# Attention in a four-layer network: one 128-column stationary for both parts of g, row sums on GpSimd, exponentials kept in PSUM

## The chip, the core and the metric

The kernel runs on one core of a Trainium2 chip. A core has a matrix engine (TensorE, PE in the rows; PEld is its weight load), VectorE (DVE), ScalarE (ACT), GpSimd (POOL) and a queue that issues transfers (SyncE, SP). They run side by side and meet at semaphores. The metric is the device time of one execution in microseconds (us), as the median of several runs.

## The reference

Four layers are applied to x of shape [8, 128, 64, 64]. The change touches the first one only, attention over the 4096 pixels of an image:

```python
theta, phi, g = [einsum('kc,bcn->bkn', w, xf) for w in (w_theta, w_phi, w_g)]   # 64 x 4096 each
attn = softmax(einsum('bkn,bkm->bnm', theta, phi), axis=-1)                     # 4096 x 4096
y = einsum('bnm,bkm->bkn', attn, g)
out = einsum('ck,bkn->bcn', w_last, y) + x
```

Layer 1 is a convolution with a Fourier transform and channel attention, layer 2 a convolution with up- and downsampling, layer 3 a linear attention with two dense maps.

## The kernel before

The eight images go through all four layers one after the other (a hardware loop on every engine; its body is written out). Each engine's order of work is the order of the code; semaphores do the rest.

For attention an image first gets its projections (`prep`): theta, phi and g are computed, and each is split into a high part rounded to fp32r and the low remainder, so that products of fp32r numbers give nearly fp32 accuracy. Then eight **blocks** of 512 queries follow, each with 32 **steps** of 128 keys (`one` on every engine; step i of block j). For step i the work is:

- PE, `scores`: two matmuls into one PSUM bank: 128 keys x 512 queries, the row maximum already subtracted through two extra rows of ThL. Before, two banks take turns, and the scores of step i+3 are issued in step i.
- ACT: `P` = exp of the bank into SBUF (L731), and `PH`, a copy of P rounded to fp32r (L740).
- DVE: `PL` = P - PH (L976).
- PE: three matmuls into a bank: gH with PH, gL with PH, gH with PL (L368 to L370). gH has a 65th column of ones, so row 64 is the softmax denominator. They are queued at the end of step i and wait for PL of step i.

Beside this runs the maximum of the next block: 32 score passes (`maxpass`, L312) are spread over steps 1 to 25, one or two a step, into two banks, and DVE reduces each a step later (`maximum`, L937). A pass waits until the one two before it is reduced. After step 27's PL, DVE combines them (`maxima`: mxn, mxr and two parts of mxHL, four small instructions), PE turns the result into two rows (`rows`, L319), and at step 30 ACT copies them into ThL (`row`, L712); the next block's first scores wait for that.

The previous block's result is finished inside the present block: ACT copies the sum to `Y` at step 3, PE applies w_last at step 5 (`outputs`, four fp32 matmuls), DVE normalises at step 7 (`scaled`), PE transposes back at step 9, DVE adds into X at step 11. In the last block there is no maximum; instead seven of eight strips of X are split for the next layer's convolution (`padded1`) on ACT and DVE.

GpSimd has little to do in attention: it copies phi into PhA during the projections and clears the borders of the padded tiles after them.

## Time and profile before

| | us |
|---|---|
| median of 3 runs | 6591.2 |
| lowest and highest run | 6585.03, 6597.09 |
| the profiled execution | 6585.78 |
| its span, first to last instruction | 6583.9 |
| busy in the span: PE / DVE / ACT / POOL | 6281.3 / 4316.1 / 3928.1 / 673.6 |

The busy time of PE is not the time in which it is at its peak: its matmuls overlap, a 128x512 one is shown 0.4 us long, and the next begins after about 0.23 us. So an engine's pace is read from the starts of its instructions, not from their lengths.

### The profile page before, as it was taken

How to read it: one execution, taken by the hardware profiler on the slowest of the kernel's cores; microseconds unless marked ns; L12 is line 12 of the kernel's file. 1: busy time of each engine (PE TensorE's matmuls, PEld its weight loads, DVE VectorE, ACT ScalarE, POOL GpSimd, SP SyncE). 2: the span in 40 equal slices, each digit the busy share in tenths (PEclk: the TensorE clock that was granted, in tenths of full speed). 3: DMA queues.
4: the chain of work that ended last, by engine and by line, in shares of the span. 5: the costliest groups of instructions: out<-in, count | busy, mean ns of one | idle time of the engine just before them, and what ended most of it. 6: DMA issues, size and time to landing. Idle time of an engine off the chain costs nothing.

```text
span 6583.9 us, 120957 instructions
## 1 busy us (share of the span) xinstructions
PE 6281.3 (95%) x38136; PEld 4808.4 (73%) x38136; DVE 4316.1 (66%) x8507; ACT 3928.1 (60%) x7171; POOL 673.6 (10%) x1348
## 2 busy tenths in 40 slices
PE   8999999999999999999999999999999999999999
PEld 5678956778567885678856788567885678866788
DVE  7863678636786467864578545785458854588545
ACT  5874368743687436864368643686436864368643
POOL 0010200102001020010200102001120011200111
PEclk9999899998999989999899998999989999899998
...
GB/s 26 1 1 1 0 27 1 1 1 0 27 1 1 1 0 27 1 1 1 0 27 1 1 1 3 24 1 1 1 10 17 1 1 1 16 11 1 1 1 13
DMA packets 22691, 41.89 MB, mean 6 GB/s; under 512 B 3949, under 2 KB 5559, under 8 KB 22199
## 3 DMA queue, kind: packets, MB, share of 16 engines
...
## 4 chain that ended last, share of the span: by engine, by line
PE 83%; DVE 8%; issue 4%; ACT 4%; DMA 1%; SPq 0%; DVEq 0%; ACTq 0%; POOL 0%; POOLq 0%
PE bank L312 7%; PE bank L324 7%; PE bank L325 7%; PE bank L368 7%; PE bank L494 7%; PE bank L370 7%; PE bank L369 7%; PE bank L602 5%; PE bank L387 4%; PE bank L574 4%; DVE mx L937 3%; PE bank L613 2%; PE bank L554 2%; PE bank L564 1%; PE bank L399 1%
## 5 line engine op out<-in xcount | busy, mean ns | idle before, releaser
L976 DVE TENSOR_TENSOR PL<-P,PH 128x512 fp32r<-128x512 f32 x2048 | 1395.9, 684 | 320.6 <-ACT PH L740 318.6
L937 DVE TENSOR_REDUCE mx<-bank 128x1 f32<-128x512 f32 x2048 | 1362.3, 686 | 141.8 <-PE bank L312 86.9
L731 ACT ACTIVATE P<-bank 128x512 f32<-128x512 f32 x2048 | 1219.1, 595 | 367.5 <-PE bank L325 264.5
L740 ACT ACTIVATE PH<-P 128x512 fp32r<-128x512 f32 x2048 | 1293.9, 632 | 61.2
L312 PE MATMUL bank<-PhS,ThH 128*128 128x512 f32 x2048 | 787.1, 417 | 41.6 <-DVE PhS L926 28.2
L324 PE MATMUL bank<-ThH,PhS 128*128 128x512 f32 x2048 | 820.2, 401 | 6.6 <-ACT ThL L712 6.2
L325 PE MATMUL bank<-ThL,PhA 66*128 66x512 f32 x2048 | 819.6, 400 | 0.0
L368 PE MATMUL bank<-PH,gH 128*65 128x512 f32 x2048 | 814.3, 398 | 3.9 <-DVE PL L976 3.9
L370 PE MATMUL bank<-PL,gH 128*65 128x512 f32 x2048 | 809.0, 395 | 0.0
L369 PE MATMUL bank<-PH,gL 128*65 128x512 f32 x2048 | 808.4, 395 | 0.0
L312 PEld LDWEIGHTS bank<-PhS,ThH 128*128 128x128 f32 x2048 | 386.4, 191 | 244.4 <-DVE mx L937 167.9
L324 PEld LDWEIGHTS bank<-ThH,PhS 128*128 128x128 f32 x2048 | 389.8, 190 | 226.3 <-ACT P L731 26.7
L325 PEld LDWEIGHTS bank<-ThL,PhA 66*128 66x128 f32 x2048 | 390.7, 191 | 86.5
L370 PEld LDWEIGHTS bank<-PL,gH 128*65 128x65 f32 x2048 | 278.2, 136 | 196.8 <-issue 2.6
L369 PEld LDWEIGHTS bank<-PH,gL 128*65 128x65 f32 x2048 | 279.9, 137 | 188.8 <-issue 3.0
L841 ACT ACTIVATE S1H<-bank 66x276 fp32r<-66x276 f32 x512 | 203.5, 398 | 277.4 <-PE bank L556 277.4
L368 PEld LDWEIGHTS bank<-PH,gH 128*65 128x65 f32 x2048 | 282.2, 138 | 104.3 <-DVE PL L976 14.8
L574 PE MATMUL bank<-dnw_sb,Yt 128*69 128x64 f32 x4096 | 344.7, 227 | 4.5 <-DVE Yt L1115 4.5
L1273 POOL MEMSET Fc<- 64x4096 f32 x8 | 28.1, 3515 | 3092.7 <-PE bank L387 3092.7
L602 PE MATMUL bank<-dnm_sb,Z 69*128 69x64 f32 x2048 | 326.2, 337 | 4.1 <-DVE Z L1120 4.1
L602 PEld LDWEIGHTS bank<-dnm_sb,Z 69*128 69x128 f32 x2048 | 321.9, 252 | 5.9 <-DVE Z L1120 5.2
L574 PEld LDWEIGHTS bank<-dnw_sb,Yt 128*69 128x69 f32 x4096 | 310.4, 142 | 15.8 <-DVE Yt L1115 5.7
...
## 6 DMA issues: line engine op xcount, KB each, us to landing
...
```

The lines of the kernel that those rows point to most:

```text
L312: pe.matmul(psA[s % 2][:, :], ThH[:, j * BW + t * 128:j * BW + (t + 1) * 128], PhS[:, k * BW:(k + 1) * BW], start=True, stop=True).then_in ...
L324: pe.matmul(psS[i % 2][:, :], PhS[:, i * 128:(i + 1) * 128], ThH[:, blk], start=True, stop=False)
L325: pe.matmul(psS[i % 2][:, :], PhA[:, i * 128:(i + 1) * 128], ThL[:, blk], start=False, stop=True).then_inc(s_ready, 1)
L368: pe.matmul(psY[par][0:CB + 1, :], gH[:, i, :], PH[:, i % 4, :], start=i == 0, stop=False)
L369: pe.matmul(psY[par][0:CB + 1, :], gL[:, i, :], PH[:, i % 4, :], start=False, stop=False)
L370: pe.matmul(psY[par][0:CB + 1, :], gH[:, i, :], PL[:, i % 4, :], start=False, stop=i == MC - 1).then_inc(pv_done, 1)
L574: last = pe.matmul(bank[6 + s][0:HK, (c * 2 + h) * W:(c * 2 + h + 1) * W], Yt[:, s, c * HU + h * HK:c * HU + (h + 1) * HK], dnw[:, :], sta ...
L602: last = pe.matmul(bank[p % 2][:, s * H:(s + 1) * H], Z[:, h, 8 * ORDER[p] + s, :], dnm[:, h, :], start=h == 0, stop=h == 1)
L731: act.activation(P[:, i % 4, :], psS[i % 2][:, :], ACT.Exp).then_inc(exp_done, 1)
L740: act.activation(PH[:, i % 4, :], P[:, i % 4, :], ACT.Copy).then_inc(ph_done, 1)
L937: v.reduce_max(mx8[:, t, k:k + 1], psA[s % 2][:, :], AX.X).then_inc(a_used, 1)
L976: v.tensor_tensor(PL[:, i % 4, :], P[:, i % 4, :], PH[:, i % 4, :].bitcast(f32), ALU.subtract).then_inc(pl_done, 1)
```

## The change

- The high and the low part of g lie side by side in one tile gA: a column of ones, 64 high columns, 64 low ones. One matmul with columns 1 to 128 multiplies PH with both (the result, 128 rows, in psYH); one with columns 0 to 64 multiplies PL (in psYL, whose row 0 sums PL). Three matmuls a step become two. PL's is issued one step later (`low`).
- The sum of PH over the keys comes from GpSimd: 28 adds of 128x512 a block and one to join two chains (`sums`); for steps 15 and 31 PE does it with a matmul with `onecol`.
- ACT leaves the exponential in its PSUM bank; PH and PL are made from there. Three score banks replace two plus the SBUF ring P, and a bank is free again when PL has been made. The scores of step i+2 are issued in step i. PH has six buffers, PL four.
- psYH and psYL have one bank each where psY had two. ACT empties them at steps 0 and 1 of the next block, and `outputs` is two halves of six fp32 matmuls at steps 5 and 9; normalising, transposing and adding move to steps 7 and 11, 13 and 15.
- GpSimd clears the padded borders between two of its copies in the projections.

```diff
-SAVE_STEP, Z_STEP, SCALE_STEP, BACK_STEP, ADD_STEP = 3, 5, 7, 9, 11
 ZW = C + 2
 NB = N // BW
 MC = N // 128
+Z_STEPS, SCALE_STEPS, BACK_STEP, ADD_STEP = (5, 9), (7, 11), 13, 15
+NS, NPH, NPL = 3, 6, 4
+DIRECT = (MC // 2 - 1, MC - 1)
+ADDS = MC - 3
...
-        gH, at = place("gH", at, [128, MC, CB + 1], f32r)
-        gL, at = place("gL", at, [128, MC, CB + 1], f32r)
-        P, at = place("P", at, [128, 4, BW])
-        PH, at = place("PH", at, [128, 4, BW], f32r)
-        PL, at = place("PL", at, [128, 4, BW], f32r)
-        Y, at = place("Y", at, [128, BW])
+        gA, at = place("gA", at, [128, MC, 2 * CB + 1], f32r)
+        PH, at = place("PH", at, [128, NPH, BW], f32r)
+        PL, at = place("PL", at, [128, NPL, BW], f32r)
+        sumA, at = place("sumA", at, [128, 2, BW])
+        sumB, at = place("sumB", at, [128, BW])
+        YH, at = place("YH", at, [128, BW])
+        YL, at = place("YL", at, [128, BW])
...
-        psS, psA, psY, psZ, psQ = bank[0:2], bank[3:5], (bank[2], bank[5]), bank[6], bank[7]
+        psS, psA, psYH, psYL, psZ = bank[0:NS], bank[3:5], bank[5], bank[6], bank[7]
...
+        def added(i):
+            if i in DIRECT:
+                return 0
+            return i + 1 if i < 2 else i - 1 if i < DIRECT[0] else i - 2
...
-                    last = pe.matmul(psQ[CB:CB + 2, t * 128:(t + 1) * 128], mxHL[:, t, :], ident[:, :], start=True, stop=True)
+                    last = pe.matmul(psZ[CB:CB + 2, t * 128:(t + 1) * 128], mxHL[:, t, :], ident[:, :], start=True, stop=True)
...
+            def scores(T):
+                i, blk = T % MC, columns(T // MC)
+                pe.matmul(psS[T % NS][:, :], PhS[:, i * 128:(i + 1) * 128], ThH[:, blk], start=True, stop=False)
+                pe.matmul(psS[T % NS][:, :], PhA[:, i * 128:(i + 1) * 128], ThL[:, blk], start=False, stop=True).then_inc(s_ready, 1)
+            def outputs(g, par, half):
+                if half == 0:
+                    pe.wait_ge(yH_saved, g + 1)
+                    pe.wait_ge(yL_saved, g + 1)
+                    pe.wait_ge(sum_step, (g + 1) * ADDS)
+                    pe.wait_ge(x1_done, g + START)
+                else:
+                    pe.wait_ge(zs_done, 2 * g + 1 + START)
+                for t in range(2):
+                    n = slice((2 * half + t) * 128, (2 * half + t + 1) * 128)
+                    pe.matmul(psZ[:, t * ZW:(t + 1) * ZW], YH[:, n], wlastH[:, :], start=True, stop=False)
+                    pe.matmul(psZ[:, t * ZW:(t + 1) * ZW], YL[0:CB + 1, n], wlastL[:, :], start=False, stop=False)
+                    last = pe.matmul(psZ[:, t * ZW + C:(t + 1) * ZW], sumA[:, par, n], ones2[:, :], start=False, stop=True)
                 last.then_inc(z_ready, 1)
...
+            def low(b, T):
+                j, i = divmod(T, MC)
+                g = b * NB + j
+                if i == 0 and not is_first(j):
+                    pe.wait_ge(yL_saved, g)
+                pe.matmul(psYL[0:CB + 1, :], gA[:, i, 0:CB + 1], PL[:, T % NPL, :], start=i == 0, stop=i == MC - 1).then_inc(pvL_done, 1)
...
             def one(b, j, par):
                 g = b * NB + j
                 for i in range(MC):
-                    if i + 3 < MC:
-                        pe.wait_ge(exp_done, g * MC + (i + 2))
-                        scores(i + 3, columns(j))
-                    elif not is_last(j):
-                        if i + 3 == MC:
+                    T = j * MC + i
+                    if T >= 1:
+                        pe.wait_ge(pl_done, g * MC + i)
+                    if i + 2 < MC or not is_last(j):
+                        if i + 2 == MC:
                             pe.wait_ge(row_written, g + 2)
-                        pe.wait_ge(exp_done, g * MC + (i + 2))
-                        scores(i + 3 - MC, columns(j + 1))
-                    if i == Z_STEP and not is_first(j):
-                        outputs(g - 1)
+                        scores(T + 2)
+                    if T >= 1:
+                        low(b, T - 1)
+                    if i in Z_STEPS and not is_first(j):
+                        outputs(g - 1, 1 - par, Z_STEPS.index(i))
...
-                            pe.wait_ge(zs_done, g + START)
+                            pe.wait_ge(x1_done, g + START)
                             rows(g + 1)
                     pe.wait_ge(ph_done, g * MC + (i + 1))
-                    pe.wait_ge(pl_done, g * MC + (i + 1) + START)
-                    pe.matmul(psY[par][0:CB + 1, :], gH[:, i, :], PH[:, i % 4, :], start=i == 0, stop=False)
-                    pe.matmul(psY[par][0:CB + 1, :], gL[:, i, :], PH[:, i % 4, :], start=False, stop=False)
-                    pe.matmul(psY[par][0:CB + 1, :], gH[:, i, :], PL[:, i % 4, :], start=False, stop=i == MC - 1).then_inc(pv_done, 1)
+                    if i == 0 and not is_first(j):
+                        pe.wait_ge(yH_saved, g)
+                    if i in DIRECT:
+                        pe.matmul(psYL[0:CB + 1, :], onecol[:, :], PH[:, T % NPH, :], start=False, stop=False)
+                    pe.matmul(psYH[:, :], gA[:, i, 1:2 * CB + 1], PH[:, T % NPH, :], start=i == 0, stop=i == MC - 1).then_inc(pvH_done, 1)
+                if is_last(j):
+                    pe.wait_ge(pl_done, (b + 1) * NB * MC)
+                    low(b, NB * MC - 1)
...
-                        outputs(b * NB + (NB - 1))
+                        outputs(b * NB + (NB - 1), 1, 0)
                     if r == 2:
+                        outputs(b * NB + (NB - 1), 1, 1)
+                    if r == 3:
                         back(b * NB + (NB - 1))
...
+            def save_high(g, j):
+                act.wait_ge(pvH_done, (g + 1) * MC)
+                if not is_first(j):
+                    act.wait_ge(z_ready, 2 * g)
+                act.activation(YH[:, :], psYH[:, :], ACT.Copy).then_inc(yH_saved, 1)
+            def save_low(g):
+                act.wait_ge(pvL_done, (g + 1) * MC)
+                act.activation(YL[0:CB + 1, :], psYL[0:CB + 1, :], ACT.Copy).then_inc(yL_saved, 1)
...
-                    act.wait_ge(pl_done, g * MC + (i - 3) + START)
-                    act.activation(P[:, i % 4, :], psS[i % 2][:, :], ACT.Exp).then_inc(exp_done, 1)
-                    if i == SAVE_STEP and not is_first(j):
-                        save(g - 1, 1 - par)
+                    act.activation(psS[T % NS][:, :], psS[T % NS][:, :], ACT.Exp).then_inc(exp_done, 1)
+                    if i == 0 and not is_first(j):
+                        save_high(g - 1, j - 1)
+                    if i == 1 and not is_first(j):
+                        save_low(g - 1)
...
-                    act.wait_ge(pv_done, g * MC + (i - 3) + START)
-                    act.activation(PH[:, i % 4, :], P[:, i % 4, :], ACT.Copy).then_inc(ph_done, 1)
+                    if T >= NPH and T % 2 == 0:
+                        old, tile = divmod(T - NPH, MC)
+                        act.wait_ge(pvH_done, g * MC + (i - NPH + 2))
+                        act.wait_ge(sum_step, g * ADDS + ((old - j) * ADDS + max(added(tile), added(tile + 1))))
+                    act.activation(PH[:, T % NPH, :], psS[T % NS][:, :], ACT.Copy).then_inc(ph_done, 1)
...
+                    if T >= NPL and T % 2 == 0:
+                        v.wait_ge(pvL_done, g * MC + (i - NPL + 2))
+                    v.tensor_tensor(PL[:, T % NPL, :], psS[T % NS][:, :], PH[:, T % NPH, :].bitcast(f32), ALU.subtract).then_inc(pl_done, 1)
...
+            def sums(b, j, par):
+                g = b * NB + j
+                for i in range(2, MC):
+                    if i in DIRECT:
+                        continue
+                    T = j * MC + i
+                    to = sumB[:, :] if i % 2 else sumA[:, par, :]
+                    of = PH[:, (T - 2) % NPH, :].bitcast(f32) if i < 4 else to
+                    pool.wait_ge(ph_done, g * MC + (i + 1))
+                    if i == 2 and j >= 2:
+                        pool.wait_ge(z_ready, 2 * (g - 1))
+                    if i == 3:
+                        pool.wait_ge(sum_step, g * ADDS + 1)
+                    if i >= 4:
+                        pool.wait_ge(sum_step, g * ADDS + added(i - 2 if i - 2 not in DIRECT else i - 4))
+                    plain(pool)
+                    pool.tensor_tensor(to, of, PH[:, T % NPH, :].bitcast(f32), ALU.add).then_inc(sum_step, 1)
+                pool.wait_ge(sum_step, g * ADDS + (ADDS - 1))
+                plain(pool)
+                pool.tensor_tensor(sumA[:, par, :], sumA[:, par, :], sumB[:, :], ALU.add).then_inc(sum_step, 1)
...
+                    if k == 3:
+                        for q in range(2):
+                            pool.wait_ge(out_sem[q], b * (NB // 2) * 16 + START)
+                        plain(pool)
+                        zeros((PH1, PL1), DIL, zero1)
+                for j in range(NB):
+                    sums(b, j, j % 2)
```

How PE's order moves around the two rows of the maximum (L319 before, L331 now), at the end of a block. Before, with the scores of step 30 first (L324, L325):

```order
L324 MATMUL bank0<-ThH_49,PhS_50 128x512 [waits exp_done]
L325 MATMUL bank0<-ThL_51,PhA_52 128x512
L319 MATMUL bank7<-ident_sb,mxHL_64 2x128 [waits mx_ready,zs_done]
L319 MATMUL bank7<-ident_sb,mxHL_64 2x128 x3
L367 REGISTER_ALU [waits ph_done]
L368 MATMUL bank2<-PH_56,gH_53 65x512 [waits pl_done]
L369 MATMUL bank2<-PH_56,gL_54 65x512
L370 MATMUL bank2<-PL_57,gH_53 65x512
L324 MATMUL bank1<-ThH_49,PhS_50 128x512 [waits exp_done]
L325 MATMUL bank1<-ThL_51,PhA_52 128x512
```

Now (L337 and L338 are scores, L367 is `low`, L398 the product with PH); the first pair is the scores of step 29:

```order
L337 MATMUL bank0<-ThH_49,PhS_50 128x512 [waits pl_done]
L338 MATMUL bank0<-ThL_51,PhA_52 128x512
L367 MATMUL bank6<-PL_55,gA_53 65x512
L331 MATMUL bank7<-ident_sb,mxHL_65 2x128 [waits mx_ready,x1_done]
L331 MATMUL bank7<-ident_sb,mxHL_65 2x128 x3
L398 MATMUL bank5<-PH_54,gA_53 128x512 [waits ph_done]
L337 MATMUL bank1<-ThH_49,PhS_50 128x512 [waits pl_done]
L338 MATMUL bank1<-ThL_51,PhA_52 128x512
L367 MATMUL bank6<-PL_55,gA_53 65x512
L398 MATMUL bank5<-PH_54,gA_53 128x512 [waits ph_done]
```

The scores of step 30 stood ahead of the rows and now stand behind them; the wait for PL has moved from the products to the scores.

ACT at the start of a block, before, steps 0 to 3 (L731 exponential, L740 PH, L723 the save):

```order
L740 ACTIVATE PH_56<-P_55 128x512 [waits pv_done,exp_done]
L728 REGISTER_ALU
L731 ACTIVATE P_55<-bank1 128x512 [waits pl_done,s_ready]
L740 ACTIVATE PH_56<-P_55 128x512 [waits pv_done,exp_done]
L728 REGISTER_ALU
L731 ACTIVATE P_55<-bank0 128x512 [waits pl_done,s_ready]
L740 ACTIVATE PH_56<-P_55 128x512 [waits pv_done,exp_done]
L728 REGISTER_ALU
L731 ACTIVATE P_55<-bank1 128x512 [waits pl_done,s_ready]
L723 ACTIVATE Y_58<-bank2 65x512 [waits z_ready,pv_done]
L740 ACTIVATE PH_56<-P_55 128x512 [waits pv_done,exp_done]
```

Now, steps 0 to 3 (L766 exponential in place, L780 PH, L755 and L759 the two saves); rows with a wait and no work come from further waits:

```order
L766 ACTIVATE bank2<-bank2 128x512 [waits s_ready]
L755 ACTIVATE YH_58<-bank5 128x512 [waits pvH_done]
L778 REGISTER_ALU [waits exp_done]
L779 ISA [waits pvH_done]
L780 ACTIVATE PH_54<-bank2 128x512 [waits sum_step]
L765 REGISTER_ALU
L766 ACTIVATE bank0<-bank0 128x512 [waits s_ready]
L759 ACTIVATE YL_59<-bank6 65x512 [waits pvL_done]
L780 ACTIVATE PH_54<-bank0 128x512 [waits exp_done]
L765 REGISTER_ALU
L766 ACTIVATE bank1<-bank1 128x512 [waits s_ready]
```

One save at step 3 has become two, at steps 0 and 1, ahead of the PH of the same step.

## Rows read from the trace of the kernel before

**Rows 1.** The page, part 1: busy us, share of the span, instructions.
```profile
PE 6281.3 (95%) x38136; PEld 4808.4 (73%) x38136; DVE 4316.1 (66%) x8507; ACT 3928.1 (60%) x7171; POOL 673.6 (10%) x1348
```

**Rows 2.** Windows, seven attention blocks: us, busy us by engine, clock, DMA.
```profile
66.00:398.00 332.00, 328.75 (x1452) 227.26 (x1453) 290.57 (x503) 273.90 (x456) 0.00 (x0) 0.99 0.00 1
```

**Rows 3.** Timeline, DVE, the maxima combined: first and eighth of image 0.
```profile
66.17 0.19 DVE L942 TENSOR_REDUCE mxn<-mx 128x4 f32<-128x32 f32 x1
...
398.33 0.18 DVE L942 TENSOR_REDUCE mxn<-mx 128x4 f32<-128x32 f32 x1
```

**Rows 4.** Timeline, PE, steps 3 and 4 of a block: start us, us, engine, line, operation.
```profile
265.22 0.40 PE L324 MATMUL bank<-ThH,PhS 128*128 128x512 f32 x1
...
266.59 0.39 PE L324 MATMUL bank<-ThH,PhS 128*128 128x512 f32 x1
```

**Rows 5.** Timeline, DVE, the same block, steps 2 to 27.
```profile
263.45 0.69 DVE L976 TENSOR_TENSOR PL<-P,PH 128x512 fp32r<-128x512 f32 x1 [0.47 <-ACT PH L740]
...
283.64 0.68 DVE L976 TENSOR_TENSOR PL<-P,PH 128x512 fp32r<-128x512 f32 x1
284.24 0.68 DVE L937 TENSOR_REDUCE mx<-bank 128x1 f32<-128x512 f32 x1
284.84 0.68 DVE L976 TENSOR_TENSOR PL<-P,PH 128x512 fp32r<-128x512 f32 x1
...
302.53 0.68 DVE L976 TENSOR_TENSOR PL<-P,PH 128x512 fp32r<-128x512 f32 x1
```

**Rows 6.** Timeline, all engines, steps 27 to 30 of the block before it.
```profile
254.66 0.68 DVE L976 TENSOR_TENSOR PL<-P,PH 128x512 fp32r<-128x512 f32 x1
...
255.47 0.17 DVE L944 CAST mxr<-mxn 128x4 fp32r<-128x4 f32 x1
...
255.93 0.17 DVE L946 COPY mxHL<-mxr 128x4 f32<-128x4 f32 x1 [0.28 <-DVE mxr L944]
...
256.01 0.15 DVE L947 TENSOR_TENSOR mxHL<-mxn,mxr 128x4 f32<-128x4 f32 x1
...
256.31 1.03 PE L319 MATMUL bank<-ident_sb,mxHL 128*2 128x128 f32 x8 [0.34 <-DVE mxHL L947]
...
257.27 0.45 PE L368 MATMUL bank<-PH,gH 128*65 128x512 f32 x1
...
257.38 0.59 ACT L712 ACTIVATE ThL<-bank 2x512 fp32r<-2x512 f32 x1 [0.77 <-PE bank L319]
...
258.66 0.69 DVE L976 TENSOR_TENSOR PL<-P,PH 128x512 fp32r<-128x512 f32 x1 [1.17 <-ACT PH L740]
```

**Rows 7.** Timeline, ACT, first steps of the block.
```profile
261.01 0.58 ACT L731 ACTIVATE P<-bank 128x512 f32<-128x512 f32 x1
261.62 0.63 ACT L740 ACTIVATE PH<-P 128x512 fp32r<-128x512 f32 x1
262.16 0.59 ACT L731 ACTIVATE P<-bank 128x512 f32<-128x512 f32 x1
...
263.82 0.59 ACT L723 ACTIVATE Y<-bank 65x512 f32<-65x512 f32 x1
264.30 0.63 ACT L740 ACTIVATE PH<-P 128x512 fp32r<-128x512 f32 x1
```

**Rows 8.** Timeline, PE, the output projection at step 5.
```profile
270.07 1.06 PE L332 MATMUL bank<-wlast_sb,Y 65*128 65x129 f32 x8
270.88 0.48 PE L312 MATMUL bank<-PhS,ThH 128*128 128x512 f32 x1
```

**Rows 9.** Timeline, DVE, normalising (step 7) and adding into X (step 11).
```profile
273.40 0.23 DVE L960 RECIPROCAL rec<-bank 128x2 f32<-128x2 f32 x2
...
274.33 0.68 DVE L976 TENSOR_TENSOR PL<-P,PH 128x512 fp32r<-128x512 f32 x1
...
280.05 0.68 DVE L970 TENSOR_TENSOR X_sb<-bank,X_sb 128x512 f32<-128x512 f32 x1
```

**Rows 10.** Timeline, ACT, two copies out of PSUM in the projections.
```profile
853.99 0.60 ACT L704 ACTIVATE ThH<-bank 128x512 fp32r<-128x512 f32 x1
854.48 0.59 ACT L706 ACTIVATE PhS<-bank 128x512 fp32r<-128x512 f32 x1
```

**Rows 11.** Lines by form, POOL: busy us, mean ns, idle us before.
```profile
L1264 POOL CAST PhA<-PhS 64x512 fp32r<-64x512 f32 x64 | 39.0, 609 | 252.2 <-ACT PhS L706 252.2
```

**Rows 12.** Windows, a stretch at the end of the projections.
```profile
65.00:70.00 5.00, 2.66 (x10) 1.30 (x10) 1.65 (x6) 0.59 (x1) 0.00 (x0) 0.50 0.00 0
```

More of the change, by code:

```diff
@@ L318, in rows @@
                 for t in range(4):
-                    last = pe.matmul(psQ[CB:CB + 2, t * 128:(t + 1) * 128], mxHL[:, t, :], ident[:, :], start=True, stop=True)
+                    last = pe.matmul(psZ[CB:CB + 2, t * 128:(t + 1) * 128], mxHL[:, t, :], ident[:, :], start=True, stop=True)
                 last.then_inc(row_ready, 1)
-            def scores(i, blk):
-                pe.matmul(psS[i % 2][:, :], PhS[:, i * 128:(i + 1) * 128], ThH[:, blk], start=True, stop=False)
-                pe.matmul(psS[i % 2][:, :], PhA[:, i * 128:(i + 1) * 128], ThL[:, blk], start=False, stop=True).then_inc(s_ready, 1)
-            def outputs(g):
-                pe.wait_ge(y_saved, g + 1)
-                pe.wait_ge(x1_done, g + START)
-                for t in range(4):
-                    last = pe.matmul((psZ, psQ)[t // 2][:, (t % 2) * ZW:(t % 2) * ZW + C + 1], Y[0:CB + 1, t * 128:(t + 1) * 128], wlast[:, :],
-                                     start=True, stop=True)
+            def scores(T):
[15 more added lines that the diff above has]
+                    last = pe.matmul(psZ[:, t * ZW + C:(t + 1) * ZW], sumA[:, par, n], ones2[:, :], start=False, stop=True)
                 last.then_inc(z_ready, 1)
             def back(g):
-                pe.wait_ge(zs_done, g + 1 + START)
+                pe.wait_ge(zs_done, 2 * g + 2 + START)
                 for t in range(4):
@@ L689, in _ @@
                 pe.wait_ge(row_written, b * NB + 1)
-                scores(0, columns(0))
-                scores(1, columns(0))
-                pe.wait_ge(exp_done, b * NB * MC + 1)
-                scores(2, columns(0))
+                scores(0)
+                scores(1)
                 blocks(pe, b, one)
@@ L703, in prep @@
                     act.wait_ge(th_ready, b * NB + (k + 1))
-                    act.activation(ThH[:, ck], psS[k % 2][:, :], ACT.Copy).then_inc(thH_done, 1)
+                    act.activation(ThH[:, ck], bank[k % 2][:, :], ACT.Copy).then_inc(thH_done, 1)
                     act.wait_ge(ph_ready, b * NB + (k + 1))
@@ L707, in prep @@
                     act.wait_ge(g_ready, b * NB + (k + 1))
-                    act.activation(gH[:, 4 * k:4 * k + 4, 0:CB], bank[6 + k % 2][:, 0:4 * CB].rearrange("p (s k) -> p s k", s=4), ACT.Copy).then_inc(gh_done, 1)
+                    act.activation(gA[:, 4 * k:4 * k + 4, 1:CB + 1], bank[6 + k % 2][:, 0:4 * CB].rearrange("p (s k) -> p s k", s=4), ACT.Copy).then_inc(gh_done, 1)
             def row(g, blk):
                 act.wait_ge(row_ready, g + 1)
-                act.activation(ThL[CB:CB + 2, blk], psQ[CB:CB + 2, :], ACT.Copy).then_inc(row_written, 1)
+                act.activation(ThL[CB:CB + 2, blk], psZ[CB:CB + 2, :], ACT.Copy).then_inc(row_written, 1)
             def padded1(b, k):
@@ L981, in one @@
                             maxima(g + 1)
[L982 to L983 removed]
+                    if i in SCALE_STEPS and not is_first(j):
+                        scaled(g - 1, SCALE_STEPS.index(i))
                     if i == ADD_STEP and not is_first(j):
```

71 lines of the change are left out of this document (32 added, 39 removed).

## The prediction

> **What bounds the kernel now.** I read the page's busy shares first: PE 95% of the span, DVE 66%, ACT 60% [rows 1]. Those are averages over four layers, so next come windows of the attention alone. In the seven blocks with a maximum pass PE is busy for 328.75 of 332 us, DVE for 290.57, ACT for 273.90, GpSimd for nothing, at a granted clock of 0.99 [rows 2]. The combined maxima of image 0 lie 332.16 us apart from the first to the eighth, so a block takes 47.45 us; there are 56 such blocks, and 8 without a maximum pass [rows 3].
>
> Then the timelines, for what each engine can do at best. PE: six matmuls from 265.22 to 266.59, so 0.23 us each [rows 4]. DVE: PL, a reduce, the next PL at 283.64, 284.24, 284.84, so 0.60 us an instruction and 1.20 us a step with one pass [rows 5]. ACT: 1.15 us a step (261.01 to 262.16) [rows 7]. A step with one pass therefore costs PE 6 x 0.23 = 1.38, DVE 1.20, ACT 1.15; a step with none PE 5 x 0.23 = 1.15, ACT 1.15. So PE sets the pace, but ACT and DVE are right behind it, and a matmul taken from PE is worth far less than its 0.23 us.
>
> A block falls into two stretches. From PL of step 2 to PL of step 27 it takes 302.53 - 263.45 = 39.1 us [rows 5]. From PL of step 27 to PL of the next step 2 it takes 263.45 - 254.66 = 8.8 us [rows 5, 6]: that is where the maxima become rows and the blocks change.
>
> **The change, stretch by stretch.**
>
> *Steps 2 to 27.* PE drops to five matmuls, 1.16 us, under DVE's 1.20. So DVE becomes the bound. Its instructions remain: 25 PL and 32 reduces at 0.60 are 34.2; normalising took 274.33 - 273.40 = 0.93 in one piece, 1.06 in two; the add into X 0.60 [rows 9]. Sum 35.9 us. PL now reads a PSUM bank; the add into X has the same operands (a bank, an SBUF tile) and its 0.68 us equals PL's [rows 9], so I charge nothing. To this come stalls. In the seven steps with two passes the second pass must wait for the reduce of the step before, which DVE makes after PL. Counted from the start of PL of the step before, PE begins its step at 0.75 (PL's 0.69 and a hand-over), has two scores, `low` and the first pass behind it at 0.75 + 4 x 0.23 = 1.67, and the reduce ends at 1.20 + 0.60 + 0.69 = 2.5: PE stands about 0.85 us. Steps 4 and 8 are such steps. Directly behind them, at steps 5 and 9, come the two halves of the projection. Four fp32 matmuls took 270.88 - 270.07 = 0.81, so 0.2 each [rows 8]; twelve instead of four are +1.6 a block, 1.2 in each half. The two together make PE 2.05 us late. The scores run two steps ahead, so PL hardly feels it; but the pass behind each half has only a step's lead on its reduce (1.2, and 0.3 for the order within the step) and comes 0.55 late: 1.1 in all. Stretch: 37.0 against 39.1, **-2.1 us**. Bounds: -3.2 if nothing stalls, 0 if the stalls are three times mine.
>
> *Steps 27 to 2, the rows.* The scores of step 30 used to be issued ahead of the rows and are now issued behind them. From the rows at 256.31 PE is free at 257.27 [rows 6]; then a product (0.23), the scores (0.23 + 0.40 until the second ends), exponential 0.59, the copy into ThL (a short ACT operation ahead of a PH takes 0.48, as 263.82 to 264.30 [rows 7]), PH 0.63, PL: 257.27 + 2.6 = 259.87, where PL of step 30 now starts at 258.66 [rows 6]. **+1.2 us.** PE, ACT and DVE all wait on this chain; nothing hides it.
>
> *Steps 27 to 2, the change of blocks.* Here there is no pass, and ACT with 1.15 us a step is the bound. The save at step 3 was hidden by PE; now two saves of 0.5 stand at steps 0 and 1, ahead of a PH that everyone needs. PH out of a bank may be quicker (two such copies start 0.49 apart, where PH to the next exponential is 0.54 [rows 7, 10]), but the further waits that stand between exponential and PH in the order take that back. **+0.9 us** (bounds +0.5 and +1.4). The third bank costs nothing in steady state: from PL's start, PL 0.69, scores 0.63, exponential 0.59 and PH 0.63 with four hand-overs below 0.1 each are under 3.0 us for three steps, against 3.45.
>
> *GpSimd.* 29 adds of 128x512 a block. No row shows a two-input operation; the copy of 64x512 takes 0.609 us [rows 11], so I bound an add by one such reading and two, 0.61 to 1.22, and take 1.22: 35 us a block, 12 less than the block, and six PH buffers hide its lag. It would have to take 1.64 us (47.45 / 29) to matter. The cleared borders stand in a gap: GpSimd waited 252.2 / 64 = 3.9 us before each copy [rows 11].
> The Trainium skill (GPSIMD Engine Reference, 3.1) gives 4497 ns for an add of 2048 elements; worked out from it, an estimate of 1.1 to 1.2 us for 512. No run here shows it yet; with it the sum is the same.
>
> *DVE's small operations beside the adds.* Before mx_ready DVE runs mxr, mxHL and a subtract, all between SBUF tiles, at 255.47, 255.93 and 256.01, with GpSimd idle [rows 2, 6]. Now an add runs most of the time. Do they disturb each other? No row shows DVE and GpSimd both reading SBUF in this way. Bounds: 0, and three whole adds, 3.7 us, straight into the chain of the rows. I take **+0.9**: half an add for the first operation, and half of that again for the second, since GpSimd has work queued behind only some of the time.
> The Trainium skill (SBUF — State Buffer, "Who interferes with whom") says that a DVE operation with two SBUF inputs, or a copy in a two-port mode, and a GpSimd operation that reads SBUF exclude each other for a whole instruction; by that rule the price would be one to two adds, 1.2 to 2.4 us. PL itself, with one input in PSUM, would be free of it.
>
> *Elsewhere.* The eight last projections, in the next layer's convolution, where PE is the bound: 8 x 8 x 0.2 = +13 us. The eight last blocks: ACT sets the pace, 32 x 0.05 less for PH out of PSUM at best: -13 us. The clearing: 0.
>
> **Sum.** Per block -2.1 + 1.2 + 0.9 + 0.9 = +0.9; times 56 = +50; +13 - 13 leaves +50. Profiled execution 6585.8 + 50 = 6636. That execution lies 5 us under the median of the runs (6591.2), within their 12 us, so I leave 6636 as it is.
>
> **Rivals.**
>
> - *A: the two engines exclude each other, in full.* Two adds a block, 2.4 us, in the chain instead of 0.9: +1.5 x 56 = +84, **6720**. For it: the add is long and runs 35 of 47 us; three operations meet it. Against it: by the time of the third operation GpSimd has run out of PH tiles, as ACT waits for the same chain. The Trainium skill's rule above (SBUF — State Buffer) states this case.
> - *B: the ends meet.* No interference, all else as summed: +50 - 0.9 x 56 = 0, **6586**.
> - *C: faster.* DVE reaches its floor of 35.9 (-3.2), no interference, and the change of blocks costs only the two saves less what a quicker PH gives back (+0.5) beside the chain's 1.2: -1.5 x 56 = -84, **6500**. It decides if DVE's starts in steps 2 to 27 lie 0.60 apart without gaps. For it: PE has no slack today and gains 0.23 us in every step. Against it: the two-pass steps and the halves come in a row.
> - *D: the clock.* Where PE idled at the end of the projections (busy 2.66 of 5 us) the granted clock stood at 0.50, the lower level [rows 12]. A longer wait for the rows could bring that into each block: 5 us at half pace cost 2.5 us, x 56 = +140, **6780**.
> - *E: a price that no row shows is far off.* An add over 1.64 us, or an exponential written into PSUM at twice its time (0.6 us more a step, 19 a block): above 6900.
>
> **How the numbers follow.** Forecast 6636 with its own range 6605 to 6690, chance 0.42; A 0.10; B 0.14; C 0.27; D 0.04; E 0.03. What a measurement can't tell from no change is 0.2%, 6578 to 6604: B lies in its middle and fills it; a little of B falls out below. So same 0.14 (most of B and the lowest edge of the forecast), slower 0.57 (forecast, A, D, E), faster 0.29. The range that holds 8 in 10 runs from 6510, which leaves out the better half of C, to 6770, which takes in A and leaves D and E out.
>
> **What would show it.** In the profile after: DVE's PL and reduce 0.60 apart and DVE as the releaser in steps 2 to 27, that stretch at 37 us; PL 27 to PL 30 at 5.1 us without interference where it was 4.0, and longer by what mxr and mxHL are late; two saves ahead of PH; GpSimd's adds near 1.2 us. I am wrong if the rows reach PE no later than now, if the stretch of steps 27 to 2 stays under 10 us, or if GpSimd's adds release ACT.

## The result and the profile after

The changed kernel takes 6657.62 us (median of 4 runs, 6654.52 to 6659.01) against 6592.49 for the kernel before on the same chip: ratio 1.0102, 95% interval 1.0086 to 1.0117. It is 65 us slower; forecast were 6636 and a range of 6510 to 6770. The shares fell on every engine but GpSimd, and the time rose. The page, part 1, of the changed kernel, answering to [rows 1]:

```profile
PE 6156.6 (93%) x37240; PEld 4710.7 (71%) x37240; DVE 4310.3 (65%) x8510; ACT 3818.9 (57%) x7235; POOL 3046.0 (46%) x3196
```

Windows over the seven blocks with a maximum pass, answering to [rows 2]: PE has lost 20 us of work, GpSimd has gained 247, and the granted clock is as good as unchanged.

```profile
66.00:398.00 332.00, 309.02 (x1323) 212.11 (x1323) 279.06 (x495) 255.35 (x453) 247.30 (x196) 0.98 0.00 1
```

Two landmarks on DVE cut the whole trace into stages: the combined maxima (`mxn`, eight an image) and the first convolution's sums (`c1s`, eight an image). Distances between their starts, summed over eight images:

| stage | before | after | difference |
|---|---|---|---|
| first block (maxima 1 to 2) | 377.8 | 353.3 | -24.5 |
| maxima 2 to 8, six intervals an image | 2286.3 | 2341.5 | +55.2 |
| maxima 8 to first `c1s`: rows, change, last block | 407.2 | 438.0 | +30.8 |
| convolution, `c1s` 1 to 8 | 251.8 | 266.3 | +14.5 |
| everything else | | | -6 |

The first block gains 3.1 us each time: DVE is the bound, with no projection to stall it. An ordinary interval loses 1.15 us (48 of them), and the last stage 3.85 us an image. On average over the 48 intervals PL of step 2 to PL of step 27 goes from 39.06 to 37.41 us (-1.65), PL of step 27 to PL of step 30 from 3.79 to 5.20 (+1.41), and from there to PL of step 2 from 4.79 to 6.18 (+1.39). Three places show why.

*Steps 2 to 27.* Timeline of the changed kernel, DVE, the block that [rows 5] show of before (start us, us, engine, line, operation, idle before it):

```profile
267.66 0.69 DVE L1016 TENSOR_TENSOR PL<-bank,PH 128x512 fp32r<-128x512 f32 x1 [0.57 <-ACT PH L780]
268.27 0.68 DVE L978 TENSOR_REDUCE mx<-bank 128x1 f32<-128x512 f32 x1
268.87 0.68 DVE L1016 TENSOR_TENSOR PL<-bank,PH 128x512 fp32r<-128x512 f32 x1
...
274.43 0.69 DVE L978 TENSOR_REDUCE mx<-bank 128x1 f32<-128x512 f32 x1 [0.70 <-PE bank L324]
...
281.16 0.69 DVE L978 TENSOR_REDUCE mx<-bank 128x1 f32<-128x512 f32 x1 [0.72 <-PE bank L324]
...
305.02 0.67 DVE L1016 TENSOR_TENSOR PL<-bank,PH 128x512 fp32r<-128x512 f32 x1
```

Starts lie 0.60 apart without a gap, except for two reduces: PE makes their passes at steps 5 and 9, behind the halves of the projection. The stretch takes 305.02 - 267.66 = 37.4 us, 1.7 less than before.

*Rows and change of blocks.* Timeline, all engines, from PL of step 27 on, as in [rows 6, 7]:

```profile
255.67 1.28 POOL L1309 TENSOR_TENSOR sumB<-sumB,PH 128x512 f32<-128x512 f32 x1
256.34 0.67 DVE L1016 TENSOR_TENSOR PL<-bank,PH 128x512 fp32r<-128x512 f32 x1
257.13 0.17 DVE L985 CAST mxr<-mxn 128x4 fp32r<-128x4 f32 x1
257.34 0.17 DVE L987 COPY mxHL<-mxr 128x4 f32<-128x4 f32 x1
257.41 1.30 POOL L1309 TENSOR_TENSOR sumA<-sumA,PH 128x512 f32<-128x512 f32 x1 [0.46 <-ACT PH L780]
257.42 0.16 DVE L988 TENSOR_TENSOR mxHL<-mxn,mxr 128x4 f32<-128x4 f32 x1
257.72 1.03 PE L331 MATMUL bank<-ident_sb,mxHL 128*2 128x128 f32 x8 [0.69 <-DVE mxHL L988]
258.68 0.51 PE L398 MATMUL bank<-PH,gA 128*128 128x512 f32 x1
259.03 0.39 PE L337 MATMUL bank<-ThH,PhS 128*128 128x512 f32 x1
260.30 0.59 ACT L743 ACTIVATE ThL<-bank 2x512 fp32r<-2x512 f32 x1
261.54 0.69 DVE L1016 TENSOR_TENSOR PL<-bank,PH 128x512 fp32r<-128x512 f32 x1 [2.51 <-ACT PH L780]
263.81 0.60 ACT L755 ACTIVATE YH<-bank 128x512 f32<-128x512 f32 x1 [0.70 <-PE bank L398]
265.02 0.69 DVE L1016 TENSOR_TENSOR PL<-bank,PH 128x512 fp32r<-128x512 f32 x1 [1.67 <-ACT PH L780]
265.30 0.59 ACT L759 ACTIVATE YL<-bank 65x512 f32<-65x512 f32 x1
```

The scores of step 30 (259.03) stand behind the rows, so PL of step 27 to PL of step 30 takes 5.20 us (4.00 before). From there to PL of step 2 it is 267.66 - 261.54 = 6.12 us (4.79 before): the save of YH first waits 0.70 us for PE's last product and then goes ahead of the PH that all wait for. The sum for this block is -1.7 + 1.2 + 1.3 = +0.8; the mean is 1.15, since the interval in [rows 5, 6] was 0.25 us longer than the mean before (302.53 - 254.66 = 47.87 against 47.6). Most of that lies in the 4.00 us of its rows: only 9 of the 56 changes before take 4.00, the other 47 take 3.74. The next one begins at 302.53 [rows 5], and its PL of step 30 is

```profile
306.27 0.69 DVE L976 TENSOR_TENSOR PL<-P,PH 128x512 fp32r<-128x512 f32 x1 [1.17 <-ACT PH L740]
```

The small DVE operations of the maxima, meanwhile, are not held up: an add ended at 256.95, and the next began only at 257.41, because GpSimd had no PH. The last two of them overlap the first 0.2 us of that add, here and in all 56 changes, and are as short as before (0.17 and 0.16 us). From PL of step 27 to the rows it is 257.72 - 256.34 = 1.38 us, against 1.43 on average before.

*The last block.* DVE's subtract of two SBUF tiles into the padded image, as a group by line and form, of before and of after, then three of its rows with GpSimd and PE beside it:

```profile
L954 DVE TENSOR_TENSOR PL<-X_sb,PH 128x512 fp32r<-128x512 f32 x64 | 43.9, 685 | 4.4 <-ACT PH L718 4.4
```
```profile
L995 DVE TENSOR_TENSOR PL<-X_sb,PH 128x512 fp32r<-128x512 f32 x64 | 93.2, 1457 | 4.4 <-ACT PH L749 4.4
```
```profile
418.20 1.26 POOL L1309 TENSOR_TENSOR sumB<-sumB,PH 128x512 f32<-128x512 f32 x1
418.53 1.48 DVE L995 TENSOR_TENSOR PL<-X_sb,PH 128x512 fp32r<-128x512 f32 x1
419.43 1.73 POOL L1309 TENSOR_TENSOR sumA<-sumA,PH 128x512 f32<-128x512 f32 x1
...
445.09 1.81 DVE L995 TENSOR_TENSOR PL<-X_sb,PH 128x512 fp32r<-128x512 f32 x1
446.83 1.87 DVE L1016 TENSOR_TENSOR PL<-bank,PH 128x512 fp32r<-128x512 f32 x3
447.56 0.51 PE L337 MATMUL bank<-ThH,PhS 128*128 128x512 f32 x1 [1.13 <-DVE PL L1016]
```

The mean goes from 0.685 to 1.457 us. The subtract that begins at 418.53 ends at 420.01, 0.55 us after the running add, and the add behind it takes 1.73 us instead of 1.26 to 1.31. Three PL then stand in a queue, and PE waits for them.

### The profile page after: what moved, and what is told of

Its sections match the earlier page's. It is cut to its first block, busy times and chain, and to the rows that moved or that the text cites. A ratio compares the mean times of both kernels' runs of the same rounds, so it can differ in the third digit from the quotient of the medians.

```text
span 6654.5 us, 123687 instructions
## 1 busy us (share of the span) xinstructions
PE 6156.6 (93%) x37240; PEld 4710.7 (71%) x37240; DVE 4310.3 (65%) x8510; ACT 3818.9 (57%) x7235; POOL 3046.0 (46%) x3196
## 4 chain that ended last, share of the span: by engine, by line
PE 53%; DVE 24%; issue 15%; ACT 6%; DMA 1%; DVEq 0%; SPq 0%; ACTq 0%; POOL 0%; POOLq 0%
DVE mx L978 11%; DVE PL L1016 8%; PE bank L527 7%; PE bank L635 5%; PE bank L420 4%; PE bank L607 4%; PE bank L337 2%; PE bank L324 2%; ACT PH L780 2%; PE bank L646 2%; PE bank L587 2%; PE bank L338 2%; PE bank L398 2%; PE bank L597 1%; PE bank L367 1%
## 5 line engine op out<-in xcount | busy, mean ns | idle before, releaser
L1016 DVE TENSOR_TENSOR PL<-bank,PH 128x512 fp32r<-128x512 f32 x2048 | 1386.4, 679 | 442.9 <-ACT PH L780 435.8
L766 ACT ACTIVATE bank<-bank 128x512 f32<-128x512 f32 x2048 | 1203.5, 588 | 462.5 <-PE bank L338 458.2
L1309 POOL TENSOR_TENSOR sumA<-sumA,PH 128x512 f32<-128x512 f32 x896 | 1170.8, 1307 | 373.9 <-ACT PH L780 367.3
L780 ACT ACTIVATE PH<-bank 128x512 fp32r<-128x512 f32 x2048 | 1222.8, 597 | 133.3 <-ACT bank L766 10.5
L1309 POOL TENSOR_TENSOR sumB<-sumB,PH 128x512 f32<-128x512 f32 x768 | 995.5, 1296 | 75.8 <-ACT PH L780 62.7
L324 PE MATMUL bank<-PhS,ThH 128*128 128x512 f32 x2048 | 869.1, 439 | 126.0 <-DVE mx L978 86.4
L337 PE MATMUL bank<-ThH,PhS 128*128 128x512 f32 x2048 | 855.4, 418 | 66.8 <-DVE PL L1016 53.4
L398 PE MATMUL bank<-PH,gA 128*128 128x512 f32 x2048 | 827.2, 404 | 30.6 <-ACT PH L780 30.6
L338 PE MATMUL bank<-ThL,PhA 66*128 66x512 f32 x2048 | 822.1, 401 | 0.0
L367 PE MATMUL bank<-PL,gA 128*65 128x512 f32 x2048 | 815.6, 398 | 2.2 <-DVE PL L1016 1.8
L324 PEld LDWEIGHTS bank<-PhS,ThH 128*128 128x128 f32 x2048 | 386.6, 191 | 548.3 <-DVE mx L978 433.1
L337 PEld LDWEIGHTS bank<-ThH,PhS 128*128 128x128 f32 x2048 | 390.5, 191 | 294.4 <-DVE PL L1016 188.2
L398 PEld LDWEIGHTS bank<-PH,gA 128*128 128x128 f32 x2048 | 390.6, 191 | 158.1 <-ACT PH L780 66.9
L1369 POOL CAST XgH<-XhH 66x132 fp32r x512 | 207.3, 405 | 557.1 <-PE bank L589 440.5
L338 PEld LDWEIGHTS bank<-ThL,PhA 66*128 66x128 f32 x2048 | 392.0, 191 | 69.0
L367 PEld LDWEIGHTS bank<-PL,gA 128*65 128x65 f32 x2048 | 284.0, 139 | 96.7 <-DVE PL L1016 8.1
```

Of the source, the lines that this page charges most:

```text
L324: pe.matmul(psA[s % 2][:, :], ThH[:, j * BW + t * 128:j * BW + (t + 1) * 128], PhS[:, k * BW:(k + 1) * BW], start=True, stop=True).then_in ...
L337: pe.matmul(psS[T % NS][:, :], PhS[:, i * 128:(i + 1) * 128], ThH[:, blk], start=True, stop=False)
L338: pe.matmul(psS[T % NS][:, :], PhA[:, i * 128:(i + 1) * 128], ThL[:, blk], start=False, stop=True).then_inc(s_ready, 1)
L367: pe.matmul(psYL[0:CB + 1, :], gA[:, i, 0:CB + 1], PL[:, T % NPL, :], start=i == 0, stop=i == MC - 1).then_inc(pvL_done, 1)
L398: pe.matmul(psYH[:, :], gA[:, i, 1:2 * CB + 1], PH[:, T % NPH, :], start=i == 0, stop=i == MC - 1).then_inc(pvH_done, 1)
L766: act.activation(psS[T % NS][:, :], psS[T % NS][:, :], ACT.Exp).then_inc(exp_done, 1)
```

## The experiments

All are edits of the changed kernel; compare with its 6657.6 us. Medians, the ratio to the kernel before with its 95% interval in brackets. Beside these runs the kernel before took 6588.9 to 6593.5 us, so a difference to 6657.6 is good to a few us. The diffs are shortened; `...` marks what is left out.

**Rows behind the scores of step 30 (e1).**

```diff
 scores(T + 2)
+if i == ROW_STEP + 1 and not is_last(j):
+    pe.wait_ge(x1_done, g + START)
+    rows(g + 1)
...
-if i == ROW_STEP:
-    pe.wait_ge(x1_done, g + START)
-    rows(g + 1)
```

> The rows (four small matmuls that wait for the combined maxima) go from step 27 to step 28 of PE's order, behind the scores of step 30 instead of ahead of them. Theory: in the changed kernel PL of step 27 to PL of step 30 takes 5.20 us, because the scores of step 30 stand behind the rows; with the scores ahead again that falls by at least the 1.2 us that I charged, and this is kept to the end of the block: 56 x 1.2 = 67 us less, 6590 us. Rival 1: the change of blocks takes it back (ACT with two saves is the bound there, and the copy of the rows into ThL still stands ahead of a PH): time within 10 us of the changed kernel's 6658 us, with PL 27 to PL 30 shorter and PL 30 to PL 2 longer by as much. Rival 2: the rows, now later, hold up the copy into ThL and with it the scores of the next block: over 6665 us.

Measured 6587.7 us [0.9984, 1.0003], 70 less. PL of step 27 to 30 is 303.31 - 299.57 = 3.74 us, as in most changes before, and the change of blocks takes back only 0.15 us (309.58 - 303.31 = 6.27, in the changed kernel 6.12):

```profile
299.57 0.68 DVE L1016 TENSOR_TENSOR PL<-bank,PH 128x512 fp32r<-128x512 f32 x1
...
303.31 0.69 DVE L1016 TENSOR_TENSOR PL<-bank,PH 128x512 fp32r<-128x512 f32 x1 [1.03 <-PE bank L367]
...
309.58 0.69 DVE L1016 TENSOR_TENSOR PL<-bank,PH 128x512 fp32r<-128x512 f32 x1 [0.57 <-ACT PH L780]
```

The 48 intervals fall by 1.31 us each. That single place in PE's order is worth as much as the whole loss.

**The saves on DVE (e3).**

```diff
-act.activation(YH[:, :], psYH[:, :], ACT.Copy)...
+v.tensor_copy(YH[:, :], psYH[:, :])...          # and YL, ahead of PL of steps 0 and 1
```

> The two saves at the change of blocks (YH at step 0, YL at step 1) go from ACT to DVE, ahead of PL of the same step. Theory: they stand in ACT's chain ahead of a PH that all wait for (the first one idles 0.70 us for PE and then takes its place); on DVE the first runs while ACT makes PH of step 0, so PL of step 31 to PL of step 2 falls from 5.0 to about 4.1 us: 56 x 0.9 = 50 us less, 6607 us. Rival: the chain of the first product of a block (it waits for the save whoever makes it) sets this stretch, and DVE's PL now stands behind the saves: within 10 us of 6658 us or above it.

Measured 6582.3 us [0.9975, 0.9993], 75 less: more than expected, the intervals fall by 1.42 us. On average PL of step 30 to PL of step 2 is back at 4.78 us (4.79 before the change). The copy uses time in which DVE stood idle:

```profile
304.75 0.69 DVE L1013 TENSOR_TENSOR PL<-bank,PH 128x512 fp32r<-128x512 f32 x1 [2.50 <-ACT PH L766]
...
306.96 0.69 DVE L996 COPY YH<-bank 128x512 f32<-128x512 f32 x1 [0.40 <-PE bank L398]
307.57 0.68 DVE L1013 TENSOR_TENSOR PL<-bank,PH 128x512 fp32r<-128x512 f32 x1
308.17 0.68 DVE L1000 COPY YL<-bank 65x512 f32<-65x512 f32 x1
```

**The projection elsewhere, in halves (e4) and in quarters (e8).**

```diff
-Z_STEPS, SCALE_STEPS, BACK_STEP, ADD_STEP = (5, 9), (7, 11), 13, 15
+Z_STEPS, SCALE_STEPS, BACK_STEP, ADD_STEP = (3, 6), (4, 8), 10, 12          # e4
+Z_STEPS, SCALE_STEPS, BACK_STEP, ADD_STEP = (2, 3, 6, 10), (4, 12), 14, 16  # e8: one tile a step
```

> The halves of the projection go from steps 5 and 9 to 3 and 6, the normalising from 7 and 11 to 4 and 8, back and add from 13 and 15 to 10 and 12. Theory: the two stalls of DVE's reduces at steps 5 and 9 (0.70 and 0.72 us) exist because each half comes right behind a step with two passes, in which PE stood waiting for a reduce; a half ahead of the first such step meets no lateness, and the second comes after DVE has spent 0.5 us on normalising. Steps 2 to 27 fall from 37.4 to about 36.2 us in the 48 blocks that have a projection: 48 x 1.2 = 58 us less, 6600 us. Rival: PE lacks the time as a whole (DVE waits for PE wherever the halves stand): the stalls turn up at steps 3 and 6 or spread out, time within 10 us of 6658 us.

Measured 6636.0 us [1.0046, 1.0073], 22 less, between the two. One stall shrank, the other stayed:

```profile
269.37 0.69 DVE L978 TENSOR_REDUCE mx<-bank 128x1 f32<-128x512 f32 x1 [0.24 <-PE bank L324]
...
274.89 0.69 DVE L978 TENSOR_REDUCE mx<-bank 128x1 f32<-128x512 f32 x1 [0.70 <-PE bank L324]
```

The reduce behind the first half still waits 0.24 us, and at step 6 PE has probably not got rid of its lateness from the two passes of step 4: by the prediction's count it gains only 0.04 us a step (1.16 against 1.20). So the size of a piece may decide and not only its place; hence quarters.

> The projection goes tile by tile to steps 2, 3, 6 and 10 (three fp32 matmuls each, 0.62 us) instead of in two halves, the normalising to steps 4 and 12, back and add to 14 and 16. Theory: a reduce stalls when PE is later than the 1.5 us lead of a pass. Behind a two-pass step PE is 0.85 us late; a half (1.25 us) on top makes 2.1 and stalls 0.6 to 0.7 us, a quarter makes 1.47 and stalls nothing. So both stalls of a block go (0.70 and 0.72 us in the changed kernel; with the halves at 3 and 6 0.24 and 0.70 were left): 48 x 1.4 = 67 us less, 6590 us. Rival: the lateness adds up over the quarters, as PE gains only 0.04 us a step on DVE: half or more of the stalls stays, 6625 us or more.

Measured 6590.6 us [0.9995, 1.0013], 67 less, the number that the theory gave, but not by its parts. In the trace the intervals fall by 1.03 us, 50 us in all instead of 67: four delays of 0.1 to 0.2 us are left. Another 12 us come from the last stages, 1.5 each, which the theory had not counted (the last block has a projection too). This edit changes size and place at once; e11 below has quarters at the old places.

**GpSimd's adds shortened, in the last block (e2) and in blocks 2 to 7 (e9).** The sums of these blocks are then incomplete; order and waits stay.

```diff
-pool.tensor_tensor(to, of, PH[:, T % NPH, :]..., ALU.add)...
+if j == NB - 1:                                                     # e2; e9: if j >= 2
+    pool.tensor_tensor(to[:, 0:8], of[:, 0:8], PH[:, T % NPH, 0:8]..., ALU.add)...
...
```

> In the last block of an image GpSimd adds only the first 8 of 512 columns of each PH tile (the sums of that block are incomplete, the order and all waits stay). Theory: the last block grew by 3.85 us because DVE's subtract into the padded image (two SBUF inputs) and GpSimd's 1.3 us adds exclude each other; without the long adds the subtract is back from 1.1 to 1.8 us to 0.69 us, and 8 blocks give back 3.5 us each: 28 us less, 6630 us. Rival: the last block is longer because of the two saves, the third bank or the new order of PE; then the subtract may get shorter but the time stays within 6 us of 6658 us.

Measured 6639.1 us [1.0051, 1.0078], 18.5 less, 10 short of the theory. The mechanism is right: the subtracts are at 0.68 again.

```profile
418.39 0.68 DVE L995 TENSOR_TENSOR PL<-X_sb,PH 128x512 fp32r<-128x512 f32 x1
...
422.30 0.68 DVE L995 TENSOR_TENSOR PL<-X_sb,PH 128x512 fp32r<-128x512 f32 x1
```

But the last stage falls by 1.57 us an image, not 3.5. I had overlooked that this stage holds a row chain and a change of blocks as well, which grew like the other 48, by 1.46 and 1.35 us (PL of step 27 to 30, and on to PL of step 2, in the changed kernel against before).

> As in e2_no_adds_last, GpSimd adds only the first 8 of 512 columns, now in blocks 2 to 7 of every image (their sums are incomplete; order and waits stay). Theory: outside the last block the adds disturb nothing: the maxima meet an idle GpSimd, PL and the reduces read a PSUM bank, and the waits for sums ahead of PH cost nothing. So the time is that of e2, 6639 us, and the distance of the combined maxima in blocks 2 to 6 stays within 0.1 us of 48.7. Rival: what I charged in the prediction is there after all, 0.9 us of each change: 40 x 0.9 = 36 us less than e2, 6603 us.

Measured 6640.3 us [1.0069, 1.0097], the same as e2; the six intervals together stay at 292.70 us an image (292.7 in the changed kernel). So outside the last block the length of the adds costs nothing.

**The strips moved (e6, e10).**

```diff
-PAD_STEPS = (5, 8, 11, 14, 17, 20, 25)
+PAD_STEPS = (8, 16, 24)   # e6: strips 3 to 7 in the convolution's rounds 0 to 4
+PAD_STEPS = (0, 1)        # e10: and strip 2 ahead of round 0
```

> Of the seven strips that ACT and DVE copy into the padded images in the last block, three stay (steps 8, 16, 24) and four move into the convolution behind it, where the eighth already was. Theory: each strip in the last block costs 0.4 us of ACT's chain and about 0.2 us of exclusion between DVE's subtract and GpSimd's adds, while the convolution is bound by PE: last block 54.75 to about 52 us, convolution unchanged at 33.3: 8 x 2.6 = 21 us less, 6637 us. Rival: the convolution waits for its strips and gives it back: within 6 us of 6658 us.

Measured 6646.7 us [1.0074, 1.0106], 11 less, and neither theory: the five runs spread from 6632.7 to 6665.8, on both sides of the changed kernel, so that no gain is shown. In the profiled one the last stage took 52.5 us in four images and 58.6 in the other four, where one subtract, begun while an add ran (443.26, 1.29 us), waited for that one and for four more in a row:

```profile
444.50 1.29 POOL L1309 TENSOR_TENSOR sumA<-sumA,PH 128x512 f32<-128x512 f32 x1
445.75 1.27 POOL L1309 TENSOR_TENSOR sumB<-sumB,PH 128x512 f32<-128x512 f32 x1
446.96 1.27 POOL L1309 TENSOR_TENSOR sumA<-sumA,PH 128x512 f32<-128x512 f32 x1
448.18 1.27 POOL L1309 TENSOR_TENSOR sumB<-sumB,PH 128x512 f32<-128x512 f32 x1
```
```profile
444.24 5.76 DVE L995 TENSOR_TENSOR PL<-X_sb,PH 128x512 fp32r<-128x512 f32 x1
449.92 1.87 DVE L1016 TENSOR_TENSOR PL<-bank,PH 128x512 fp32r<-128x512 f32 x3
```

> The changed kernel, with the strips of the last block put where GpSimd makes no adds: strips 0 and 1 at steps 0 and 1 (GpSimd has ended the sums of the block before and waits for PH of step 2), strip 2 ahead of the convolution's first round, 3 to 7 in its rounds 0 to 4. Theory: DVE's subtract of two SBUF tiles is stretched only beside adds; each one now takes 0.69 us (1.1 to 1.8 in the changed kernel, up to 5.8 with the strips at steps 8, 16, 24), the last block falls from 54.75 to about 51.5 us in all eight images alike, the convolution stays at 33.3: 8 x 3.2 = 26 us less, 6632 us. Rival: the subtracts are long for another reason (their place behind a PL, the memory that they write): they stay over 1 us in the convolution too, and the time within 8 us of 6658 us.

Measured 6640.2 us [1.0072, 1.0101], 17 less. Away from the adds the subtract takes 0.68 to 0.69 us; the one beside the closing add takes 1.10. The convolution stays at 33.29 us, the last stage falls by 2.0 us on average, where I expected 3.2. The place was right, the gain two thirds of it: on average PL of step 2 to 31 falls by 3.0 us (37.83 to 34.80), but the two strips at steps 0 and 1 lengthen the change into this block by 1.0 (PL of step 30 to PL of step 2, 6.14 to 7.18).

```profile
411.49 0.68 DVE L996 TENSOR_TENSOR PL<-X_sb,PH 128x512 fp32r<-128x512 f32 x1
413.39 0.68 DVE L996 TENSOR_TENSOR PL<-X_sb,PH 128x512 fp32r<-128x512 f32 x1
453.03 1.10 DVE L996 TENSOR_TENSOR PL<-X_sb,PH 128x512 fp32r<-128x512 f32 x1 [1.76 <-ACT PH L749]
457.92 0.68 DVE L996 TENSOR_TENSOR PL<-X_sb,PH 128x512 fp32r<-128x512 f32 x1
```

**One part undone: the sums back on PE (e5).**

```diff
-DIRECT = (MC // 2 - 1, MC - 1)
-ADDS = MC - 3
+DIRECT = tuple(range(1, MC))   # tile 0 is summed in step 1
+ADDS = 0                       # no adds on GpSimd; sumA is zero
...
```

> One part of the change undone: PH's sums go back from GpSimd to PE, as one matmul a step with the column of ones for every tile (sumA is set to zero and still goes into the projection, so the number of fp32 matmuls stays). All else is as in the changed kernel. Theory: GpSimd's part is worth having, since it lets DVE be the bound in steps 2 to 27. With it undone PE has six products in a step again: 25 x 6.28 x 0.23 = 36.1 us, 2.5 for the halves and 0.4 for back make 39.0 us for steps 2 to 27 where they now take 37.4: +1.6 x 56 = +90 us, less some 13 to 19 us in the last blocks (no adds beside the padded subtract): about 6730 us. Rival: GpSimd's adds cost as much as they free (waits for sums ahead of PH, exclusion): 6658 us or less.

Measured 6835.1 us [1.0360, 1.0392], 177 more. Attention accounts for 102 of it in the trace (first blocks +20, intervals +90, last stages -8), more than the 71 to 77 that were worked out, since an interval loses 1.9 us and not 1.6. The other part lies in layers that the edit doesn't touch (one loop of layer 2 takes some 7 us longer in the first image); its cause stays open. In attention GpSimd's sums are worth having.

**All together (e7, e11).**

```diff
+PAD_STEPS = (0, 1)
+Z_STEPS, SCALE_STEPS, BACK_STEP, ADD_STEP = (2, 3, 6, 10), (4, 12), 14, 16     # e7
+Z_STEPS, SCALE_STEPS, BACK_STEP, ADD_STEP = (5, 9, 13, 17), (11, 19), 21, 23   # e11
+# rows at step 28 behind scores and low; YH, YL and the rows' copy on DVE
```

> All edits together on the changed kernel: rows behind the scores and the low product of step 28; the two saves and the copy of the rows into ThL on DVE; the projection in quarters at steps 2, 3, 6, 10; the strips apart from the adds. Theory: the four stretches are different ones, so the gains add up: 70 for the rows, 75 for the saves, 67 for the quarters, 26 for the strips, and 0.5 us in each of 56 changes for the row copy that leaves ACT's chain, 28: 6658 - 266 = 6392 us, well under the kernel before. Rival: DVE, which now bounds most of the block, has no room for the copies, and the chain of the first product of a block limits the change of blocks whatever is moved: no more than the best two together, 6510 us or more.

Measured 6457.4 us [0.9789, 0.9816], 200 less than the changed kernel and 2.0% under the kernel before. That is 65 short of the theory; two gains are missing. The rows' copy brought nothing: on DVE it still stands ahead of PL of step 30. On average PL of step 27 to 30 takes 3.46 us (3.74 in e1), and on to PL of step 2 it is 5.09 (4.78 in e3). And two stalls are back, with which steps 2 to 27 take 37.11 us (36.37 in e8):

```profile
294.91 0.69 DVE L992 CAST ThL<-bank 2x512 fp32r<-2x512 f32 x1
295.63 0.69 DVE L1017 TENSOR_TENSOR PL<-bank,PH 128x512 fp32r<-128x512 f32 x1
...
302.86 0.69 DVE L959 TENSOR_REDUCE mx<-bank 128x1 f32<-128x512 f32 x1 [0.22 <-PE bank L324]
...
304.69 0.69 DVE L959 TENSOR_REDUCE mx<-bank 128x1 f32<-128x512 f32 x1 [0.55 <-PE bank L324]
```

> All edits together as in e7_all, with the quarters at steps 5, 9, 13 and 17 instead of 2, 3, 6 and 10 (normalising at 11 and 19, back and add at 21 and 23). In e7_all the reduces of steps 2 and 3 still wait 0.22 and 0.55 us for PE, since two quarters follow each other at once at the start of a block, where PE no longer has time in hand. Theory (PE's lateness against the lead of a pass): no two quarters in neighbouring steps, so 0.62 us each on top of at most 0.85 stays under 1.5, and the 0.77 us go: 48 x 0.75 = 36 us less, 6421 us. Rival: the sum of PE's work is what counts and the waits only move: 6447 us or more.

Measured 6436.3 us [0.9751, 0.9780]: 21 less than e7, 2.35% under the kernel before, the fastest of all. Steps 2 to 27 take 36.70 us. In the block examined no reduce stands waiting for PE as in e7, but delays of 0.1 to 0.2 us remain behind the quarters, so 21 of the 36 us came. The reduce that a half at step 5 held up by 0.70 us in the changed kernel comes 0.1 us late behind a quarter at the same step, so that here the size of the piece decides:

```profile
307.70 0.67 DVE L1017 TENSOR_TENSOR PL<-bank,PH 128x512 fp32r<-128x512 f32 x1
308.39 0.69 DVE L959 TENSOR_REDUCE mx<-bank 128x1 f32<-128x512 f32 x1
```

## Why the prediction was right

The direction and most mechanisms held. The forecast was 22 us too low, and that it came so close was partly luck: a charge of 50 us that was not there covered several that were too small. Without it the same sum gives 6586 us, rival B's time and no slowdown at all. By the averages of the trace the terms fell short by 15 us (steps 2 to 27, the first blocks included), 12 (the rows), 27 (the change of blocks) and 21 (the last blocks).

- *Steps 2 to 27, -2.1.* Measured -1.7. DVE became the bound at 0.60 us an instruction, and the stalls came at steps 5 and 9, 0.70 and 0.72 us where I had 0.55. Over 48 blocks some 20 us less are gained than forecast. Quarters (e8) give back 1.03 us of the 1.42.
- *The rows, +1.2.* Measured 5.20 - 4.00 = +1.2 in the block of [rows 6], which I took for typical; on average it is +1.41. The mechanism held: undoing it alone gave 70 us back.
- *Change of blocks, +0.9.* Measured +1.3, on average +1.39, still inside the bounds. That is 27 us more over 56 changes. What I had not seen is the 0.70 us in which ACT, at the save, waits for PE's last product. Moving the saves gave 75 us.
- *Small operations beside the adds, +0.9.* This step failed: nothing. GpSimd is without PH when the first ones run, the last two are as short as before beside the start of an add, and short adds change no interval. My argument against rival A (GpSimd runs out of tiles) held from the first operation on. So 50 us were charged for nothing.
- *Elsewhere: the convolution, +13.* Measured +14.5.
- *Elsewhere: the last blocks, -13.* This step failed too. Less the row chain and the change, 2.8 of the 3.85 us an image, they cost some 1.0 us each instead of saving 1.6. ACT's pace did not improve even with short adds (PL of step 2 to 31: 36.25 us in e2, 36.33 before), and the exclusion cost 1.57 us; without it the blocks would have saved some 0.5. I looked for DVE operations with two SBUF inputs only in the chain of the maxima and missed the seven strips. Together the step was wrong by 21 us.
- *First blocks.* I charged all 56 blocks alike; the eight first have no projection and gained 3.1 us.
- *GpSimd's add, 1.22.* Measured 1.29 to 1.31; off the path.
- *The other rivals.* C's sign was there in the main (starts 0.60 apart, with two gaps), but the rows and the change of blocks ate it. D: the clock stayed at 0.98. E: an exponential left in PSUM costs no more, 588 ns against 595 ns into SBUF.

Rival A's mechanism thus exists, in another place and for 12 to 13 us of trace (18.5 by the medians). The Trainium skill's rule (SBUF — State Buffer, "Who interferes with whom") says that a DVE operation with two SBUF inputs and a GpSimd operation that reads SBUF exclude each other, and that one input in PSUM escapes it. The trace agrees on both: 1.457 us against 0.685 for the subtract, 0.679 for PL with a PSUM input beside the same adds. It names issue order as what decides who waits; if the order of starts is that of issue, the subtract of e6, which lost to four adds that began after it, does not fit that.
